# Key-query product formed in layer 0, value folding and GpSimd casting moved later: a two-layer cross-attention and expert kernel on eight cores

## The chip, the cores and the metric

The kernel runs on all 8 cores of one Trainium2 chip. Every core gets 128 of the 1024 tokens and its own copy of the context and of all weights, and no core talks to another. The metric is the device time of one execution in microseconds, which is that of the slowest core. A profile shows one execution. Cores differ, mostly by when their transfers land, so spans of one execution differ by some microseconds between cores.

## What is computed

```python
# x: (1, 1024, 128), ctx: (1, 6404, 128), all float32
x = x + (layernorm(x) @ W1.T + (ctx @ W2.T).sum(1) / 6404 + b)      # layer 0, mean over the context
x = x + moe0(layernorm(x))     # 8 experts 128->512->128 with gelu, top-1, times its gate
x = x + attention(layernorm(x), ctx)                                # layer 1, 16 heads of 64
x = x + moe1(layernorm(x))     # a shared and 8 routed gated experts, top-1

def attention(xn, ctx):
    Q, K, V = xn @ Wq.T + bq, ctx @ Wk.T + bk, ctx @ Wv.T + bv      # 1024 wide: 16 heads of 64
    p = softmax(Q K.T / 8)                                          # 6404 keys
    return (p V) @ Wo.T
```

Both kernels avoid forming K and V. Scores are (Wk_h.T (Wq_h xn + bq_h)) times the raw context, and the output uses Wv_h.T Wo_h, a 128x128 matrix for each head ("the folded values"), on the weighted mean of the raw context.

## The kernel before

The program is a row of blocks. In a block each engine (TensorE, VectorE, ScalarE, GpSimd and SyncE, which issues the DMAs) has its own instruction list, ordered by hand, with semaphores between them. A block ends when all five engines have come to its end; only then does any engine begin the next block.

**Layer 0** (`layer0_block`). `FirstLoads` issues all early DMAs on one queue: the tokens, the transposed context `ctxT` in 8 pieces (3.3 MB), the small layer 0 tensors, the layer 0 expert weights `up0` and `down0` in four parts each of 512 KB, then `wqT` and `wk` (512 KB each) with `bq`, `bk` and `bv`, then `wo` and `wv` (512 KB each), and last the context by tiles of 128 keys, `ctx_tiles`, in 8 pieces. As pieces of `ctxT` land, ScalarE casts them to fp16 (L358), VectorE sums them (L454) and GpSimd makes the fp16 rest (L343). The sum gives the context's mean and with it x (L399, L472). Then come a LayerNorm, the router (L406), a softmax over eight logits, and the eight experts (`up` L415, gelu L379, `down` L426, add L489). Between them TensorE does matmuls that nobody reads, `keep_warm` (L122). GpSimd's list in this block ends with `value_bias` (L346), which needs `bv`, and with casts of the first two pieces of `ctx_tiles` to fp16 (L351), which need those pieces.

**Attention** (`attention_block`) opens with TensorE folding the values of four head pairs (L594) and `keep_warm`, while VectorE and ScalarE do a LayerNorm; then transposition (L161), the rest of the folding, `query(0)` (L603), ScalarE adding the query bias (L785), `key_query(0)` (L609, L612), `value_bias_out` (L618), and ScalarE and VectorE cutting the result in an fp16 high part `q_h` (L789) and low part `q_l` (L879). Then the main loop over turns t begins. 104 of these are steps: 8 groups of two heads by 13 steps of four key tiles. Step t issues the score matmuls (L634, L635, L638: three fp16 products for one fp32 one). In group 0 ScalarE copies the scores out in two halves (L741) and VectorE keeps a running maximum in halves (L891); in steps 1 to 7 the next pair's query is made between them, with `query`, `add_query_bias`, `key_query`, `take_high` and `take_low`. After step 12 VectorE folds the maxima, TensorE turns them (L670), VectorE and ScalarE make the shift, and TensorE spreads it (L675). VectorE subtracts it from the scores of step t - 15 (L944), ScalarE takes the exponential (L759), GpSimd makes the fp16 rest (L857), and at t = 19 TensorE begins to weigh the context tiles with them (L659 to L661), 24 matmuls a step. So from turn 13 to turn 18 TensorE has scores only. The context rests `ctx_l` (L852) must be done before the first weighing. After the loop comes a block with layer 1's experts.

## Time and profile before

| | |
|---|---|
| device time, three runs | 386.22, 386.3, 386.5 us (median 386.3) |
| the profiled execution | 386.57 us |
| span of its slowest core (7) | 384.8 us; the others 379.2 to 383.7 us |
| TensorE busy on core 7 | 350.3 us, 91% |
| VectorE, ScalarE, GpSimd busy | 78%, 68%, 63% |

The span runs from a core's first instruction to its last; the profiled execution's time holds 1.8 us around it. TensorE's busy time includes the `keep_warm` matmuls and waits inside overlapping instructions, so a high share doesn't say that useful work filled it. Shares over the whole span hide that the first 55 us are a chain of short steps. In the rows, a line is that of the kernel before, and PEld is TensorE's weight load. The two passes of an fp32 matmul count as two instructions there.

### The profile page before, as it was taken

The page shows a single profiled execution, that of the slowest core. Times are in us where ns is not written, and L with a number is a line of the kernel's source. Part 1 is how long each engine was busy: PE and PEld are TensorE (multiplying, and loading weights), DVE is VectorE, ACT ScalarE, POOL GpSimd, SP SyncE. Part 2 cuts the span into 40 slices and gives each one's busy share as a digit, 9 for nine tenths or more (in the row PEclk, how much of TensorE's full clock was granted, in tenths as well). Part 3 has the DMA queues.
Part 4 walks back from the last instruction along what each step waited for, and adds up shares of the span by engine and source line. Part 5 has one row for each costly group of instructions (what it writes and reads, how often), then busy time and mean ns, then how long its engine had stood idle before and what let it go on. Part 6 is the DMA issues. An engine that isn't in the chain of part 4 may idle for free. (4 is left out here: it accounts for less than half of the span.)

```text
span 384.8 us, 10384 instructions; the slowest of 8 cores (379.2 to 384.8 us)
## 1 busy us (share of the span) xinstructions
PE 350.3 (91%) x4439; PEld 325.6 (85%) x4439; DVE 301.6 (78%) x412; ACT 261.5 (68%) x352; POOL 240.8 (63%) x156
## 2 busy tenths in 40 slices
PE   1289499987999999999999999999999999798997
PEld 1279487766999989989999999999999999698987
DVE  3762227889999989898989989898999989981553
ACT  3655267767878878786778778777868785982311
POOL 2650589005766767787788787766757677975500
PEclk9999889999999999999999999999999999989999
DMA  7999800600000000000000000000000006600000
GB/s 172 293 324 294 285 13 2 247 0 2 3 2 2 2 3 2 2 2 2 3 2 2 2 2 3 2 2 3 2 2 2 2 2 226 269 2 2 3 2 9
DMA packets 5727, 21.02 MB, mean 55 GB/s; under 512 B 1305, under 2 KB 1714, under 8 KB 5298
## 3 DMA queue, kind: packets, MB, share of 16 engines
q1 hardware_dynamic: 5682, 20.36, 16.3%
q8 instruction: 35, 0.57, 0.6%
q14 instruction: 10, 0.08, 0.1%
HBM read 20.30 MB, written 0.07 MB: 53 GB/s over the span
## 5 line engine op out<-in xcount | busy, mean ns | idle before, releaser
L857 POOL TENSOR_TENSOR score_ring<-score_ring 128x1024 f16<-128x1024 f32 (+1 forms) x100 | 186.0, 1864 | 86.9 <-ACT score_ring L759 86.6
L659 PE MATMUL pv<-ctx_h,score_ring 128*128 128x129 f16 x816 | 144.1, 221 | 0.4 <-POOL score_ring L857 0.3
L661 PE MATMUL pv<-ctx_h,score_ring 128*128 128x129 f16 x816 | 144.1, 220 | 0.0
L660 PE MATMUL pv<-ctx_l,score_ring 128*128 128x128 f16 x816 | 144.0, 219 | 0.0
L944 DVE TENSOR_TENSOR score_ring<-score_ring,side 128x1024 f32<-128x1024 f32 (+1 forms) x104 | 123.0, 1190 | 0.5 <-PE side L675 0.5
L749 ACT ACTIVATE score_ring<-scores 128x1024 f32<-128x1024 f32 (+1 forms) x91 | 91.7, 1007 | 42.4 <-issue 27.3
L759 ACT ACTIVATE score_ring<-score_ring 128x1024 f32<-128x1024 f32 (+1 forms) x104 | 107.2, 1036 | 15.8 <-DVE score_ring L944 14.8
L634 PE MATMUL scores<-region 128*128 128x256 f16 x408 | 111.3, 273 | 3.7 <-DVE running_max L902 2.5
L638 PE MATMUL scores<-region 128*128 128x256 f16 x408 | 111.2, 273 | 0.0
L635 PE MATMUL scores<-region 128*128 128x256 f16 x408 | 111.2, 273 | 0.0
L902 DVE TENSOR_TENSOR running_max<-scores,running_max 128x1024 f32<-128x1024 f32 x77 | 94.1, 1222 | 19.0 <-ACT score_ring L749 16.8
L660 PEld LDWEIGHTS pv<-ctx_l,score_ring 128*128 128x128 bf16 x816 | 80.4, 99 | 0.9
L659 PEld LDWEIGHTS pv<-ctx_h,score_ring 128*128 128x128 bf16 x816 | 80.0, 98 | 1.5 <-ACT score_ring L759 0.5
L661 PEld LDWEIGHTS pv<-ctx_h,score_ring 128*128 128x128 f16 x816 | 79.8, 98 | 0.0
L634 PEld LDWEIGHTS scores<-region 128*128 128x128 f16 x408 | 40.5, 99 | 9.3 <-DVE running_max L902 4.2
L638 PEld LDWEIGHTS scores<-region 128*128 128x128 f16 x408 | 39.9, 98 | 4.6
L635 PEld LDWEIGHTS scores<-region 128*128 128x128 f16 x408 | 39.9, 98 | 3.6
L343 POOL TENSOR_TENSOR region<-score_ring,region 128x896 f16<-128x896 f32 (+2 forms) x8 | 13.6, 1731 | 13.5 <-DVE region L153 7.7
L891 DVE TENSOR_TENSOR running_max<-scores,running_max 128x512 f32<-128x512 f32 x22 | 15.0, 691 | 4.1 <-ACT score_ring L741 4.1
L741 ACT ACTIVATE score_ring<-scores 128x512 f32<-128x512 f32 (+1 forms) x26 | 15.2, 589 | 3.0 <-PE scores L638 2.3
L1102 ACT ACTIVATE score_ring<-up_ps 128x512 f32<-128x512 f32 x9 | 5.4, 597 | 14.9 <-PE up_ps L1074 14.9
L1012 POOL TENSOR_TENSOR region<-region 128x512 f16<-128x512 f32 x9 | 9.1, 1043 | 8.5 <-DVE xT L153 8.5
(183 smaller groups left out, 366.7 us busy)
## 6 DMA issues: line engine op xcount, KB each, us to landing
ctx_raw<-in_up SPq DMA_DIRECT2D x1, 2304.0 KB, 8.8
region<-in_gate SPq DMA_DIRECT2D x1, 2304.0 KB, 10.9
region<-in_down SPq DMA_DIRECT2D x1, 2304.0 KB, 15.2
score_ring<-in_ctxT SPq DMA_DIRECT2D x5, 448.0 KB, 7.0
score_ring<-in_up SPq DMA_DIRECT2D x4, 512.0 KB, 13.4
score_ring<-in_down SPq DMA_DIRECT2D x4, 512.0 KB, 14.5
ctx_raw<-in_ctx_tiles SPq DMA_DIRECT2D x5, 384.0 KB, 15.0
ctx_raw<-in_ctx_tiles SPq DMA_DIRECT2D x3, 448.0 KB, 15.5
```

The lines of the kernel that those rows point to most:

```text
L634: nc.tensor.matmul(out, ops.ctxT_h[:, keys], ops.q_h[:, q], start=True, stop=False)
L635: nc.tensor.matmul(out, ops.ctxT_l[:, keys], ops.q_h[:, q], start=False, stop=False)
L638: last = nc.tensor.matmul(out, ops.ctxT_h[:, keys], ops.q_l[:, q], start=False, stop=True)
L659: nc.tensor.matmul(out, high(t)[:, p], ops.ctx_h[:, tile, 0:AUG], start=begin, stop=False, skip_group_check=True)
L660: nc.tensor.matmul(out[:, 0:D], high(t)[:, p], ops.ctx_l[:, tile, :], start=False, stop=False, skip_group_check=True)
L661: last = nc.tensor.matmul(out, low(t)[:, p], ops.ctx_h[:, tile, 0:AUG], start=False, stop=end, skip_group_check=True)
L741: nc.scalar.activation(slot(t)[:, i * BANK:i * BANK + w], bank(u)[:, 0:w], ACT.Copy).then_inc(evacuated, 1)
L749: nc.scalar.activation(slot(t)[:, 0:w], score_ps[t % 2][:, 0:w], ACT.Copy).then_inc(evacuated, units_of(s))
L759: nc.scalar.activation(slot(t)[:, 0:w], slot(t)[:, 0:w], ACT.Exp, scale=EXP_SCALE).then_inc(exp_done, 1)
L857: nc.gpsimd.tensor_tensor(low(t)[:, 0:w], slot(t)[:, 0:w], high(t)[:, 0:w], ALU.subtract).then_inc(rest_done, 1)
L902: nc.vector.tensor_tensor(running, scores, running, ALU.max).then_inc(max_done, units_of(s))
L944: nc.vector.tensor_tensor(by_tile, by_tile, spread(g).unsqueeze(1).to_broadcast([P, n, ROWS]), ALU.subtract).then_inc(shift_done, 1)
```

## The change

1. `wq` and `wk` (now laid out by pair, `wk` with `bk` as its 129th column) are loaded right behind `ctxT` and the small tensors and ahead of the layer 0 expert weights. `b1`, `bq`, `bk` and `bv` become one tensor `biases` and one DMA. `wo` and `wv` are loaded last.
2. In layer 0 TensorE multiplies the query weights with the key weights for all 16 heads (`multiply`, three thirds), in the place of 17 `keep_warm` matmuls, and ScalarE copies the products out (`take_product`): four copies between the root of the LayerNorm and the exponential, two between the loading of the gelu table and the first gelu.
3. In attention a query is now one product with the ready matrix: `query(p)` is two matmuls, and the bias is added while ScalarE and VectorE cut it in high and low. `add_query_bias` and `key_query` are gone. A new `key_bias` is made by eight narrow matmuls in the prologue.
4. Value folding and `value_bias_out` move out of the prologue to turns 14, 16 and 15. ScalarE's copies of the folded values move to turns 15 and 17.
5. GpSimd's layer 0 list loses `value_bias` and the two casts; all eight casts, the rests and `value_bias` are in attention, the casts behind that LayerNorm's `normed`. GpSimd's layer 0 list gains four narrow operations for the biases (`set_pairs`).
6. Each LayerNorm loses one VectorE instruction: ScalarE adds epsilon as the bias of its root.

```diff
@@ go_on
-        for dst, s, done in [(self.b1[:], src["b1"], self.b_loaded),
-                             (self.b2[:], src["b2"], self.b_loaded)]:
-            sp.dma_start(dst, s).then_inc(done, 16)
+        self.aw.load_queries(sp)
+        sp.dma_start(self.b2[:], src["b2"]).then_inc(self.b2_loaded, 16)
         for i in range(EXPERT_PARTS):
...
-        self.aw.load_queries(sp)
-        self.aw.load_values(sp)
...
             sp.dma_start(self.ctx[:, tile_piece(i), :], ctx_tiles[:, tile_piece(i), :]).then_inc(self.ctx_loaded[i], 16)
+        self.aw.load_values(sp)
@@ LayerNorm.vector
-        link(nc.vector.bn_aggr(self.mv[:], self.stats[:]))
-        nc.vector.tensor_scalar(self.rstd[:], self.mv[:, 1:2], EPS, None, ALU.add).then_inc(self.var_ready, 1)
+        nc.vector.bn_aggr(self.mv[:], self.stats[:]).then_inc(self.var_ready, 1)
+        dve.wait_ge(self.var_ready, 1)
         dve.wait_ge(self.rooted, 1)
@@ layer0_block, gpsimd
+                    set_pairs()
                     pool.wait_ge(ln1.ready, 1)
...
-            pool.wait_ge(first.aw.queries_loaded, 80)
-            nc.gpsimd.tensor_tensor(first.value_bias.rearrange("p (n t) -> p n t", t=TOK),
...
-            for i in CTX_HIGH_EARLY:
-                pool.wait_ge(first.ctx_loaded[i], 16)
-                nc.gpsimd.tensor_copy(ops.ctx_h[:, tile_piece(i), 0:D], first.ctx[:, tile_piece(i), :]).then_inc(first.ctx_high, 1)
@@ layer0_block, scalar
+            def take_product(third):
+                for i in range(2):
+                    act.wait_ge(multiplied[i], third + 1)
+                    cut = product_of(third_of(third), i)
+                    nc.scalar.activation(ops.key_query[:, cut], product_ps[third][i][:, 0:cut.stop - cut.start], ACT.Copy).then_inc(ops.product_taken, 1)
...
             ln1.scalar(act)
+            for third in range(2):
+                take_product(third)
             act.wait_ge(shifted, 1)
             nc.scalar.activation(ex[:], ex[:], ACT.Exp).then_inc(exped, 1)
 
             nc.scalar.activation(ops.table_warmer[:], ones[:, 0:1], ACT.Gelu)
+            take_product(2)
@@ layer0_block, tensor
+            def multiply(third):
+                pairs = third_of(third)
+                for pair in pairs:
+                    for i in range(2):
+                        cut = slice((pair - pairs[0]) * WK_W, (pair - pairs[0] + 1) * WK_W)
+                        done = nc.tensor.matmul(product_ps[third][i][:, cut], first.aw.wq[head_rows(i), pair_cols(2 * pair)],
+                                                first.aw.wk[head_rows(i), pair * WK_W:(pair + 1) * WK_W], start=True, stop=True)
...
-            keep_warm(nc, b2_ps, ones16, 22)
+            keep_warm(nc, b2_ps, ones16, 10)
+            pe.wait_ge(first.aw.queries_loaded, 32)
+            multiply(0)
+            multiply(1)
             ln1.tensor(pe)
-            keep_warm(nc, b2_ps, ones16, 5)
+            multiply(2)
...
-            keep_warm(nc, b2_ps, ones16, 17)
+            keep_warm(nc, b2_ps, ones16, 12)
@@ attention_block
-        QUERY_AT = range(1, PAIRS)
+        QUERY_AT = {1: 1, 3: 2, 5: 3, 7: 4, 9: 5, 10: 6, 11: 7}
+        QUERY_BK_AT = 2
+        FOLD_AT, VALUE_BIAS_AT = {STEPS + 1: 0, STEPS + 3: 1}, STEPS + 2
@@ attention_block, tensor
-            pe.wait_ge(aw.values_loaded, 32)
-            for pair in range(4):
-                fold_values(pair)
-            keep_warm(nc, pv_ps, ones16, 16)
+            pe.wait_ge(ops.pairs_set, 2)
+            make_key_bias(0)
+            keep_warm(nc, pv_ps, ones16, 4)
             ln2.tensor(pe)
-            fold_values(4)
             keep_warm(nc, pv_ps, ones16, 6)
-            pe.wait_ge(aw.queries_loaded, 80)
             pe.wait_ge(ln2.ready, 1)
+            pe.wait_ge(ops.product_taken, 6)
             query(0)
-            for pair in range(5, PAIRS):
-                fold_values(pair)
-            key_query(0)
-            value_bias_out()
-            pe.wait_ge(fold_taken, 4)
+            make_key_bias(1)
@@ attention_block, tensor, in turn t behind the scores
+                    if t in FOLD_AT:
+                        pe.wait_ge(aw.values_loaded, 32)
+                        fold_values(FOLD_AT[t])
+                    if t == VALUE_BIAS_AT:
+                        value_bias_out()
@@ attention_block, vector
+                if t == VALUE_BIAS_AT:
+                    dve.wait_ge(bias_full, 1)
+                    nc.vector.tensor_tensor(x[:], x[:], value_bias_ps, ALU.add).then_inc(bias_added, 1)
                 b = t - SHIFT_LAG
                 if 0 <= b < TOTAL:
                     subtract_shift(b)
```

## Rows read from the trace of the kernel before

**Rows 1.** All cores: span and granted clock, two of the eight

```profile
...
core 5: 379.2 us, clock 0.995
...
core 7: 384.8 us, clock 0.987
...
```

**Rows 2.** Core 5, line 634: score matmuls' weight loads, first and last start

```profile
...
L634 PEld LDWEIGHTS scores<-region x408: 95/98/181, 49.3 to 312.2; 128*128 128x128 f16 x136
...
```

**Rows 3.** Core 7, line 634: the same on the slowest core

```profile
...
L634 PEld LDWEIGHTS scores<-region x408: 95/98/181, 54.7 to 317.6; 128*128 128x128 f16 x136
...
```

**Rows 4.** Core 7, timeline, 32 to 62 us: start, us, engine, line, operation

```profile
...
38.17 1.95 PE L426 MATMUL down_ps<-score_ring,running_max 128*128 128x128 f32 x16
...
40.88 0.20 ACT L382 ACTIVATE table_warmer<-ones 128x1 f32<-128x1 f32 x1
43.85 1.75 POOL L351 CAST ctx_h<-ctx_raw 128x768 f16<-128x768 f32 x2 [3.20 <-DMA ctx_raw<-in_ctx_tiles]
...
45.94 0.29 DVE L138 BATCH_NORM_STATS2 ln_stats<-x 128x6 f32<-128x128 f32 x1 [5.44 <-PEq L306]
...
47.11 1.02 DVE L143 TENSOR_SCALAR scaled<-x,ln_mv,ln_rstd 128x128 f32<-128x128 f32 x1
...
51.65 0.75 PEld L594 LDWEIGHTS scores<-score_ring 64*128 64x128 f32 x12
...
52.98 2.03 PE L618 MATMUL side<-score_ring 128*128 128x128 f32 x16
53.43 9.79 POOL L852 TENSOR_TENSOR ctx_l<-ctx_raw,ctx_h 128x768 f16<-128x768 f32 x6
...
```

**Rows 5.** Core 7, windows: stretch, busy time by engine, clock, DMA share

```profile
...
46.00:55.00 9.00, 9.00 (x81) 8.06 (x82) 2.54 (x8) 4.02 (x8) 7.38 (x14) 0.71 0.16 64
...
```

**Rows 6.** Core 1, timeline of ScalarE, 39 to 60 us

```profile
...
41.55 0.20 ACT L382 ACTIVATE table_warmer<-ones 128x1 f32<-128x1 f32 x1
...
```

**Rows 7.** Core 7, timeline, 0 to 32 us: the end of layer 0's first half

```profile
...
20.74 1.39 PE L122 MATMUL b_ps<-ones 128*128 128x128 bf16 x22
...
22.21 1.28 ACT L368 ACT_TABLE_LOAD   x1
...
22.43 0.34 DVE L143 TENSOR_SCALAR region<-x,ln_mv,ln_rstd 128x128 f32<-128x128 f32 x1
...
22.83 0.33 PE L161 MATMUL turn_ps<-ident,region 128*128 128x128 f32 x1 [0.70 <-DVE region L143]
...
23.63 0.36 PE L406 MATMUL router_ps<-router,region 128*128 128x8 f32 x2 [0.19 <-DVE region L153]
...
24.72 1.28 ACT L370 ACT_TABLE_LOAD   x1
...
26.12 2.16 ACT L379 ACTIVATE running_max<-up_ps,b 128x128 f32<-128x128 f32 x8
...
26.61 1.17 PE L426 MATMUL down_ps<-score_ring,running_max 128*128 128x128 f32 x8 [0.73 <-ACT running_max L379]
...
```

**Rows 8.** Core 7, line 284: loads of layer 0's down weights, issue to landing

```profile
...
L284 SPq DMA_DIRECT2D score_ring<-in_down x4: 487/613/688, 9.9 to 13.6; - x4
...
DMA to landing us min/median/max: 11.6/14.5/20.3
```

**Rows 9.** Core 7, timeline of ScalarE, 54 to 112 us

```profile
...
57.51 0.36 ACT L785 ACTIVATE region<-side,bq 128x128 f32<-128x128 f32 x1
...
59.94 0.36 ACT L785 ACTIVATE region<-pv,bq 128x128 f32<-128x128 f32 x1
...
74.00 6.11 ACT L741 ACTIVATE score_ring<-scores 128x512 f32<-128x512 f32 x10 [0.29 <-PE scores L638]
...
```

**Rows 10.** Core 7, timeline of VectorE, 54 to 112 us

```profile
...
74.63 5.28 DVE L891 TENSOR_TENSOR running_max<-scores,running_max 128x512 f32<-128x512 f32 x8 [0.40 <-ACT score_ring L741]
...
87.55 1.21 DVE L944 TENSOR_TENSOR score_ring<-score_ring,side 128x1024 f32<-128x1024 f32 x1
...
```

**Rows 11.** Core 7, timeline of TensorE, 79.5 to 98 us

```profile
...
85.17 0.28 PE L675 MATMUL side<-diagonal,ones 128*128 128x256 bf16 x1
...
```

More of the change, by code:

```diff
@@ L328, in layer0_block, with product_of @@
         up_done, gelu_done, down_done, added = sem("up0_done"), sem("gelu0_done"), sem("down0_done"), sem("added0")
-        ln0 = LayerNorm(nc, ctx, "ln0", x, ident, turn_ps[:, 0:TOK], xT0, spare(5))
-        ln1 = LayerNorm(nc, ctx, "ln1", x, ident, turn_ps[:, TOK:2 * TOK], xT1, spare(6))
+        ln0 = LayerNorm(nc, ctx, "ln0", x, ident, eps, turn_ps[:, 0:TOK], xT0, spare(5))
+        ln1 = LayerNorm(nc, ctx, "ln1", x, ident, eps, turn_ps[:, TOK:2 * TOK], xT1, spare(6))
         block = ctx.enter_context(nc.Block())
         part = E // EXPERT_PARTS
+        pairs_cleared = sem("pairs_cleared")
+        multiplied = [sem(f"key_query_full{i}") for i in range(2)]
+        product_ps = [up_ps, down_ps, [linear_ps, b2_ps]]
+        third_of = lambda third: range(3 * third, min(PAIRS, 3 * third + 3))
+        def product_of(pairs, i):
+            return slice((i * PAIRS + pairs[0]) * WK_W, (i * PAIRS + pairs[-1] + 1) * WK_W)
         block.sync(first.go_on)
@@ L370, in _ @@
             nc.scalar.activation(ops.table_warmer[:], ones[:, 0:1], ACT.Gelu)
[L371 removed]
+            take_product(2)
+            act.wait_ge(first.aw.biases_loaded, 16)
             for e in range(E):
@@ L605, in key_query, with fold_values @@
-            def key_query(p):
-                pe.wait_ge(query_ready, p + 1)
-                for i in range(2):
-                    at = (head_rows(i), cols_of(p))
-                    nc.tensor.matmul(query_ps(p)[:, i * BANK:i * BANK + TOK], aw.wk[head_rows(i), pair_cols(2 * p)], ops.query[at], start=True, stop=True)
-                if p == 0:
-                    pe.wait_ge(bk_spread, 2)
-                nc.tensor.matmul(query_ps(p)[:, BANK + TOK:BANK + TOK + 2], ops.query[:, cols_of(p)], bk_pairs[:, 2 * p:2 * p + 2],
-                                 start=True, stop=True).then_inc(keyed, 1)
+            def fold_values(half):
+                if half:
+                    pe.wait_ge(fold_taken, 2)
+                for pair in range(4 * half, 4 * half + 4):
+                    for i in range(2):
+                        at = (head_rows(i), pair_cols(2 * pair))
+                        done = nc.tensor.matmul(fold_ps[i][:, pair % 4 * D:(pair % 4 + 1) * D], aw.wv[at], aw.wo[at], start=True, stop=True)
+                        if pair % 4 == 3:
+                            done.then_inc(folded_values[i], 1)
@@ new lines, in make_key_bias, with query @@
+            def make_key_bias(half):
+                for p in range(half * PAIRS // 2, (half + 1) * PAIRS // 2):
+                    heads = slice(2 * p % (HEADS // 2), 2 * p % (HEADS // 2) + 2)
+                    done = nc.tensor.matmul(key_bias_ps(half)[:, heads], aw.wk[:, p * WK_W:p * WK_W + D], ops.bq_pairs[:, 2 * p:2 * p + 2],
+                                            start=True, stop=True)
+                done.then_inc(key_bias_full, 1)
+            def query(p):
+                if p >= 3:
+                    pe.wait_ge(q_low, p - 1)
+                for i in range(2):
+                    done = nc.tensor.matmul(query_ps(p)[:, i * TOK:(i + 1) * TOK], key_query[:, head_product(2 * p + i)], xT, start=True, stop=True)
+                done.then_inc(query_full, 1)
@@ L615, in value_bias_out, with query_bk_out @@
+            def query_bk_out():
+                pe.wait_ge(ops.pairs_set, 4)
+                by_head = key_query[:].rearrange("p (h w) -> p h w", w=WK_W)
+                nc.tensor.matmul(bk_ps, ones[:], ops.bq_bk[:], start=True, stop=False)
+                nc.tensor.matmul(bk_ps, xT, by_head[:, :, D], start=False, stop=True).then_inc(bk_full, 1)
             def value_bias_out():
-                pe.wait_ge(first.bias_spread, 1)
+                pe.wait_ge(bias_spread, 1)
+                pe.wait_ge(q_low, PAIRS)
@@ L617, in value_bias_out @@
                 for pair in range(PAIRS):
-                    done = nc.tensor.matmul(side(1)[:, TOK:TOK + D], first.value_bias[:, pair * TOK:(pair + 1) * TOK], aw.wo[:, pair * D:(pair + 1) * D],
+                    done = nc.tensor.matmul(value_bias_ps, first.value_bias[:, pair * TOK:(pair + 1) * TOK], aw.wo[:, pair * D:(pair + 1) * D],
                                             start=pair == 0, stop=pair == PAIRS - 1)
```

224 lines of the change are left out of this document (126 added, 98 removed).

## The prediction

> **What bounds the kernel now.** I read the spans of all cores first, then the start of the main loop on each, then the timeline of core 7 from 0 to 62 us and from 74 to 98 us, and last one stretch of windows.
>
> The spans of one execution lie 5.6 us apart, 379.2 us on core 5 and 384.8 us on core 7 [rows 1]. The main loop's first score matmul loads its weights at 49.3 us on core 5 and at 54.7 us on core 7 [rows 2, 3]. That leaves 329.9 us on one core and 330.1 us on the other. So whatever makes core 7 late happens before the main loop, and no engine gives back any of it later. A microsecond won before the loop should be a microsecond of span, and the question of this change is how early the loop starts on the latest core.
>
> On core 7 two things lie ahead of the loop. First, layer 0 is done on ScalarE, its last engine but GpSimd, at 40.88 + 0.20 = 41.1 us, but GpSimd is still in its casts until 43.85 + 1.75 = 45.6 us, since it had waited 3.20 us for the context tiles, and VectorE starts the attention's LayerNorm at 45.94 us after 5.44 us of idle time [rows 4]. That is a wait of 4.5 us for work that the next LayerNorm does not need. Second, from there to the first scores it takes 54.7 - 45.9 = 8.8 us, a chain through LayerNorm, folding, two stages of query, and the value bias (its 16 matmul instructions start at 52.98 us and take 2.03 us) [rows 4]. TensorE's granted clock over 46 to 55 us is 0.71 [rows 5]: it sat still in the wait and ran part of this at 1.2 GHz, not 2.4.
>
> **The boundary.** With the casts and the value bias out of GpSimd's list, ScalarE's end sets the block's end. The latest core is then not core 7 but one like core 1, whose ScalarE ends layer 0 at 41.55 + 0.20 = 41.75 us [rows 6]. A block begins 0.35 us after its last engine (45.94 - 45.6 = 0.34) [rows 4]. If layer 0 cost nothing more, attention would begin at 42.1 us.
>
> **What layer 0 pays.** The price is in ScalarE's order, worked out on core 7 [rows 7].
> - TensorE starts its 22 warm matmuls at 20.74 us, 0.063 us each. Ten end at 21.4 us. Then it waits for the weights. They take the place in the queue of the first `up` and `down` part, of the same size. That `down` part was issued at 9.9 us and landed 11.6 us later, at 21.5 us [rows 8], behind two small loads that now come after. I take 21.5 us, with 21.0 and 22.5 us as ends.
> - A half-height fp32 product costs 0.75/6 = 0.125 us (12 instructions, two for each) [rows 4]. The first twelve take 1.5 us, to 23.0 us, and the transposition, at 22.83 us before, is 0.2 to 0.3 us late. The last four (0.5 us) fit between transposition and logits (22.83 to 23.63 us), where warm matmuls were.
> - ScalarE's four copies of 387 columns: 512 columns take 0.61 us (10 in 6.11) [rows 9], 128 take 0.27 us (8 in 2.16) [rows 7], so about 0.5 us each. They run from 22.4 us, when the first third is done, to 24.5 us. Before, the exponential's table was loaded right after the root, at 22.21 us, in the wait for the logits. Copies need no table, so the load now stands behind them: 24.5 to 25.8 us. The exponential (0.2) and the gelu's load (1.28) and its first use (0.2) end at 27.5 us, and two copies of 258 columns (0.39 us each, by the same two rows) at 28.3 us. The first gelu was at 26.12 us. That is 2.2 us; on core 1, whose TensorE is late with warm matmuls at this place, I take 2.4 us. Ends: 1.0 us (products ready earlier, loads overlapped) and 4 us.
>
> The trace has a table load at 1.28 us, and the gelu at 26.12 us starts 0.12 us after the second load ends at 24.72 + 1.28 = 26.00 us [rows 7]. The Trainium skill (ScalarE: Activation LUTs, What ACT_TABLE_LOAD costs) adds a drain of about 1380 ns to each switch of set. By the trace two loads cost what is in the sum. By the page both would be 1.4 us longer, and with them newly on the path the sum would come to 382.2 us. The row decides, and I see no drain there.
>
> The expert weights arrive 1.05 MB later. From the first `down` part's landing (21.5 us) to the last one's (13.6 + 20.3 = 33.9 us at the latest) 3.1 MB landed, 0.25 MB a microsecond [rows 8]. So the last part lands at 38.1 us. It is needed with the last two experts, at 38.17 us before [rows 4] and 40.4 us then. It is hidden, with 2 us to spare, and three small loads less help it. Attention then begins on the latest core at 41.75 + 2.4 + 0.35 = 44.5 us.
>
> **The prologue.** Statistics to normalising took 47.11 - 45.94 = 1.17 us [rows 4]; without the addition of epsilon (0.19 with its wait) 0.98 us. Normalising took 1.02 us here beside GpSimd's casts, and 0.34 us in layer 0 [rows 4, 7]. Now the casts wait for it, so 0.4 us. From transposition to the matmul that uses it: 23.63 - 22.83 = 0.80 us [rows 7]. Two full-height products: a quarter of the value bias's eight, 0.5 us [rows 4]. Two ScalarE copies of 128 columns, 0.55 us, and two VectorE operations on 128x128, 0.34 us each [rows 7], 0.7 us with the hand-over. Sum 3.9 us to where scores run freely. The narrow `key_bias` products (eight, under 0.25 us each) lie inside the LayerNorm and beside the two copies. The loop starts at 48.4 us on the latest core, against 54.7 us: **-6.3 us**. TensorE no longer sits still before it, so its clock should stay up.
>
> **Group 0.** Steps 1 to 7 had a period of 59.94 - 57.51 = 2.43 us [rows 9], with TensorE, ScalarE and TensorE again taking turns on the query. Steps without a query took two halves of 0.66 us on VectorE (8 in 5.28) [rows 10], 1.32 us. A step with a query now has VectorE at 1.32 + 0.68 = 2.0 us, ScalarE at 1.2 + 0.55 = 1.8 us and TensorE near that. Seven of these instead of seven at 2.43 us is **-2.5 us** with 0.4 us off for the extra turn 2. Ends: 0 and -4 us.
>
> **The first shift.** TensorE, with scores only, has room, but the order matters. Folding half the values (8 products, 1.0 us) fits in turn 14. In turn 15 the value bias (2.0 us) stands ahead of the spreading of the shift, at 85.17 us before [rows 11], and so that comes at 87.2 us in the same clock. VectorE reached its first subtraction at 87.55 us [rows 10], so the spreading is just in time and VectorE pays the addition, 0.3 us. But TensorE's next scores are 1.1 us late behind it, and ScalarE has two copies of 512 columns (1.2 us) more in turn 15, in a gap, and in turn 17, in none. VectorE was the bound here, and gets its inputs late once. I take **+1.8 us**; ends 0.3 us (the addition alone) and 4 us (TensorE's second folding and ScalarE's copies in a row behind 2.0 us of value bias).
>
> GpSimd: eight casts of 0.88 us and eight rests of 1.63 us (9.79/6) [rows 4] take 20.1 us from about 46 us, so it is done by 66 us, 68 us with the value bias. Turn 15 comes near 73 us (48.4 us, 21 us for group 0, 3 us for two turns). It is not on the path.
>
> Layer 1's LayerNorm gives another **-0.2 us**.
>
> **Sum.** -6.3 - 2.5 + 1.8 - 0.2 = -7.2 us on the profiled execution's 386.57 us: 379.4 us. The median before is 0.3 us lower, so 379.1 us.
>
> **Rivals.**
> - *The clock falls in layer 0* (0.11). TensorE is through with the first two experts' `up` at about 26 us (16 instructions of 0.127 us, as the value bias has, from 23.9 us). It waited 0.73 us for the gelu then [rows 7], and would wait 2.6 us now. Core 7's longest wait, 41.1 to 45.9 us, was followed by a stretch at 0.71 [rows 4, 5]. If 2.6 us is enough, the experts run at 1.2 GHz for a while; half of a 7 us stretch lost is 3.5 us: 382.6 us. Against it: TensorE has just had some 5 us of matmuls, and the row shows the fall only behind the longest wait. The Trainium skill (TensorE: Matmul & The Clock Gate, Part 1) has an idle array fall to 1.2 GHz and rise with activity, which would do this.
> - *The folding is the new wait* (0.15). The shift costs 4 us or more and group 0 gives little: 382.5 us.
> - *Layer 0 pays little* (0.08). The loads overlap, the weights are early, the shift costs 0.3 us: 376.3 us.
> - *The expert weights starve layer 0* (0.04), the one on the slower side. Their part lands at 38.1 us by the sum above, and each microsecond past 40.4 us ends layer 0 a microsecond later. It makes the kernel slower when it lands past 40.4 + 7.2 = 47.6 us, at half the rate shown: 388 us. Against it is a queue that ran at its rate throughout.
> - *No change* (0.02): the same mechanism at 47 us, which eats just the gain.
>
> The forecast has the rest, 0.60, and its own range is 377.2 to 381.5 us. Faster by over 0.2% (about what a measurement here can tell from no change) is all but the last two: 0.94; same 0.02; slower 0.04. The range that leaves out under 2 in 10 reaches to the second rival and to the third: 376.2 to 382.8 us.
>
> **What would show it.** GpSimd's list in layer 0 ends near 30 us, and VectorE's wait before the attention's LayerNorm is under 2.5 us on the latest core. The exponential's table load stands behind four copies, and the first gelu starts near 28.3 us on core 7. The loop starts at 47 to 48.5 us on all cores, with the clock at 1.00. Steps 1 to 12 take 20 to 21 us. The first subtraction of the shift comes at most 1 us later, counted from the end of group 0, and the first weighing 1 to 2 us later. The prediction is wrong if the queries' weights land past 22.5 us, if the clock falls between 26 and 29 us, or if the remaining time after the loop's start is not 329 us.

## The result, and the profile after

The changed kernel takes 379.75 us in the median of four runs (378.6 to 380.8), the kernel before 386.3 us on the same chip. The ratio is 0.983, with a 95% interval of 0.980 to 0.987: faster by 1.3 to 2.0%. The forecast was 379.1 us. Some executions of these kernels, of the kernel before too, run at a lower granted clock on one die or on both and take 400 us or more; the times given here are medians of the others, where a kernel has others.

The spans of the changed kernel's profiled execution, and its clock; the kernel before had 379.2 to 384.8 us here [rows 1]:

```profile
core 0: 377.8 us, clock 0.986
core 1: 371.6 us, clock 0.999
...
core 4: 378.8 us, clock 0.986
...
core 7: 371.3 us, clock 1.000
```

The spread has grown from 5.6 to 7.5 us. The mean of the eight spans fell by 6.8 us (381.5 to 374.7), the slowest core by 5.9 us (384.8 to 378.8, both rounded), and the slowest core is the time.

The boundary on core 4, now the slowest (start, us, engine, line, operation):

```profile
44.97 0.20 ACT L413 ACTIVATE table_warmer<-ones 128x1 f32<-128x1 f32 x1
...
45.47 0.29 DVE L140 BATCH_NORM_STATS2 ln_stats<-x 128x6 f32<-128x128 f32 x1 [0.87 <-PEq L310]
45.47 1.02 PE L665 MATMUL pv<-bq_pairs,score_ring 128*128 128x2 f32 x8 [0.59 <-PEq L310]
...
46.61 0.34 DVE L145 TENSOR_SCALAR scaled<-x,ln_mv,ln_rstd 128x128 f32<-128x128 f32 x1
...
47.08 4.02 POOL L909 CAST ctx_h<-ctx_raw 128x768 f16<-128x768 f32 x5 [1.16 <-issue]
...
48.73 1.71 PE L665 MATMUL side<-bq_pairs,score_ring 128*128 128x2 f32 x8
...
50.30 0.37 PE L702 MATMUL scores<-region 128*128 128x256 f16 x1
```

The wait of 5.44 us in front of the statistics [rows 4] is 0.87 us now, and the block begins 0.30 us after ScalarE's end. Normalising takes 0.34 us instead of 1.02. Statistics to scores took 8.8 us on core 7 before; here it is 4.6 us by the first weight load (line 702, at 50.09 us), and 3.7 us on the other seven cores.

Layer 0 on core 7 and, below it, the same place on core 3, answering to [rows 7]:

```profile
20.14 0.94 PE L422 MATMUL up_ps<-score_ring 64*128 64x129 f32 x12
...
21.11 0.88 ACT L381 ACTIVATE key_query<-up_ps 128x387 f32<-128x387 f32 x2 [0.26 <-PE up_ps L422]
...
21.68 0.33 PE L163 MATMUL turn_ps<-ident,region 128*128 128x128 f32 x1
...
22.77 1.28 ACT L398 ACT_TABLE_LOAD   x1
...
24.30 1.28 ACT L400 ACT_TABLE_LOAD   x1
...
26.23 1.15 ACT L410 ACTIVATE running_max<-up_ps,biases 128x128 f32<-128x128 f32 x4
```

On core 3, where the first gelu starts at 27.93 us:

```profile
28.44 1.48 PE L474 MATMUL down_ps<-score_ring,running_max 128*128 128x128 f32 x8 [1.89 <-ACT running_max L410]
29.72 1.91 PE L461 MATMUL up_ps<-region,score_ring 128*128 128x128 f32 x8
```

From the transposition to the first gelu it is 4.55 us on every core; it was 3.29 [rows 7]. TensorE waits 1.88 to 1.89 us for that gelu, on every core. On core 3 the next eight `up` instructions then take 1.91 us; at full speed eight take 1.06. Two windows of that stretch and two of the attention's start say why (stretch, busy time by engine, then the granted clock, DMA share and GB/s). First core 3:

```profile
27.00:36.00 9.00, 7.56 (x49) 7.26 (x50) 3.55 (x9) 5.38 (x20) 3.36 (x3) 0.81 0.99 319
```

Core 4, and core 7:

```profile
46.00:55.00 9.00, 8.72 (x54) 7.09 (x54) 3.07 (x10) 4.20 (x8) 7.92 (x9) 0.62 0.06 24
```

```profile
46.00:55.00 9.00, 9.00 (x85) 8.24 (x84) 7.64 (x16) 7.63 (x16) 9.00 (x9) 1.00 0.03 10
```

Read PE's busy time beside its count: core 4 and core 7 are both "busy", one with 54 instructions, the other with 85. The clock fell to 1.2 GHz in layer 0 on cores 0, 2, 3 and 5 (from between 29.1 and 30.0 us on), and at the attention's start on core 0 (from 49.9 to 53.3 us) and on core 4, twice as long:

```profile
47.50:54.30 6.80, 6.79 (x35) 5.41 (x32) 2.25 (x6) 2.13 (x6) 6.80 (x9) 0.50 0.01 5
```

The stages in us, with full clock and with the fall. "Group 1's first evacuation" is ScalarE's first copy of whole scores, right behind the last one of group 0; where a text below says "last evacuation of group 0", this is the point meant:

| stretch | before | after, full clock | after, clock fell |
|---|---|---|---|
| first gelu to ScalarE's end of layer 0 | 15.0 | 15.0 | 16.6 |
| statistics to first scores | 6.7 to 8.9 | 3.7 | 4.6 on core 4 |
| first scores to group 1's first evacuation ("group 0") | 26.2 | 22.2 | 23.9 on cores 0 and 4 |
| from there to the first weighing | 12.6 | 13.8 | 13.8 |
| from there to the end | 290.0 to 291.3 | 290.1 | 291.1, 291.0 on cores 0 and 4 |

So the fall cost 1.6 us in layer 0, 1.7 us in group 0, and on core 4 another 0.9 us in the prologue. The last row holds one more fall. On core 4, and about there on core 0, the clock is low again near the end of attention:

```profile
330.80:334.20 3.40, 3.20 (x27) 3.14 (x28) 3.38 (x3) 3.40 (x6) 2.23 (x3) 0.50 0.01 2
```

The cores that show this fall take 291.0 us or more over that row, and the others 290.2 us or less. In the kernel before it is on all cores but core 3, which takes 290.0 us. It costs the slowest core 1 us in both kernels, and no experiment here touches it.

In group 0 a step with a query takes 64.08 to 65.83 us on core 7, 1.75 us, VectorE being the bound:

```profile
64.08 0.60 DVE L947 SCALAR_TENSOR_TENSOR region<-pv,key_bias,region 128x128 f16<-128x128 f32 x2
64.59 1.32 DVE L966 TENSOR_TENSOR running_max<-scores,running_max 128x512 f32<-128x512 f32 x2
65.83 0.60 DVE L947 SCALAR_TENSOR_TENSOR region<-pv,key_bias,region 128x128 f16<-128x128 f32 x2
...
74.00 0.28 DVE L1063 TENSOR_TENSOR x<-x,pv 128x128 f32<-128x128 f32 x1
74.19 1.21 DVE L1019 TENSOR_TENSOR score_ring<-score_ring,side 128x1024 f32<-128x1024 f32 x1
```

### The profile page after: what moved, and what is told of

The parts are those of the page before. It is cut to its first block and busy times, and to the rows that moved or that the text cites. A ratio compares the mean times of both kernels' runs of the same rounds, so it can differ in the third digit from the quotient of the medians.

```text
span 378.8 us, 10385 instructions; the slowest of 8 cores (371.3 to 378.8 us)
## 1 busy us (share of the span) xinstructions
PE 348.7 (92%) x4425; PEld 326.5 (86%) x4425; DVE 301.9 (80%) x412; ACT 262.8 (69%) x358; POOL 241.3 (64%) x159
## 3 DMA queue, kind: packets, MB, share of 16 engines
q1 hardware_dynamic: 5250, 20.37, 16.6%
## 5 line engine op out<-in xcount | busy, mean ns | idle before, releaser
L819 ACT ACTIVATE score_ring<-scores 128x1024 f32<-128x1024 f32 (+1 forms) x91 | 91.7, 1008 | 41.8 <-issue 25.9
```

The source lines that it names most:

```text
L819: nc.scalar.activation(slot(t)[:, 0:w], score_ps[t % 2][:, 0:w], ACT.Copy).then_inc(evacuated, units_of(s))
```

## The experiments

**1. GpSimd's part alone.** The kernel before, with its late work moved behind attention's `ln2.normed`.

```diff
-            pool.wait_ge(first.aw.queries_loaded, 80)
-            (value bias, two casts)          in layer 0
+            pool.wait_ge(ln2.normed, 1)
+            (value bias, eight casts)        in attention
```

> The kernel before, with GpSimd's value bias and all eight casts of the context in the attention block behind its LayerNorm; nothing else of the change. Theory (the wait at the block boundary is most of the gain): attention's statistics start 0.3 us after ScalarE's end of layer 0, near 41 to 42 us on every core instead of 42.6 to 45.9 us, TensorE is still at 2.4 GHz, and the main loop starts 6.8 us later, as on core 5 before, so at 48 to 49 us on all cores; from there to the end 330 us as before. Ratio near 0.987 (381.3 us). Rival (the product made in layer 0 and the moved folding are most of the gain): the loop starts at 51 us or later, ratio 0.995 or above.

Measured: 380.2 us, ratio 0.985 (0.982 to 0.989). The statistics start 0.29 us after ScalarE on every core; group 0 keeps its 26.2 us. So the wait at the boundary was for GpSimd's late work, and this edit alone gives nearly all that the whole change gives. Statistics to scores took 6.4 us on five cores, but 7.4 to 9.4 on three. On those three TensorE waits for `wv`, which lands at 42.4 to 43.1 us; on core 6, the slowest, the granted clock is also 0.57 over 44 to 48 us:

```profile
42.77 1.16 PE L587 MATMUL scores<-score_ring 64*128 64x128 f32 x16 [1.72 <-DMA score_ring<-in_wv]
43.87 1.65 PE L122 MATMUL pv<-ones 128*128 128x128 bf16 x16
```

**2. Two casts back in layer 0.** The changed kernel with these.

```diff
+            for i in range(2):               behind the layer-0 rests
+                pool.wait_ge(first.ctx_loaded[i], 16)
+                nc.gpsimd.tensor_copy(ops.ctx_h[:, tile_piece(i), 0:D], ...)
```

> The kernel after, with the casts of the first two context pieces back at the end of GpSimd's list in layer 0. Theory (layer 0 is now so much longer that the first context pieces land about when it ends): the boundary costs 0 to 1.5 us, not the 4.5 us that it cost before; the latest core's attention starts at 45.5 to 46.5 us; ratio near 0.985. Rival (the casts cost their full wait here too): attention starts 3 us or more after ScalarE's end of layer 0, ratio 0.992 or above.

The clock of cores 4 and 5 was granted at 0.81 from 60 to 200 us in this kernel's profile, and all its times lie at 400 to 402 us; so its time says nothing of the edit, and the two ratios stay untested. On all cores the stage before can be read: the statistics start 0.29 us after ScalarE's end (42.16 to 42.45 us on core 0). With the queue as it is now, two casts are hidden in layer 0. The first context tile lands at 35.4 to 38.9 us here, and landed at 39.7 to 43.8 us in the kernel before, where `wo` and `wv` (1 MB) stood ahead of it in the queue and layer 0 was shorter.

**3. The exponential's table loaded early.** One column of exponential right behind the root of layer 0's second LayerNorm.

```diff
             ln1.scalar(act)
+            nc.scalar.activation(exp_warmer[:], ones[:, 0:1], ACT.Exp)
             for third in range(2):
```

> The kernel after, with one ScalarE activation of one column with the exponential right behind the root of layer 0's second LayerNorm, ahead of the product's copies. Theory (layer 0 pays for the exponential's table load, which stands behind the four copies): the load starts before the copies and the copies end near 1.3 us later than now or in part inside the wait for the products, the exponential follows them with no load between, and the first gelu is 0.5 to 0.8 us earlier counted from the transposition, since the wait for the first third (0.3 to 1.4 us) is filled. Rival (the load's place is free): the first gelu stays at 4.5 us behind the transposition.

Measured: 378.55 us, ratio 0.981 (0.977 to 0.985). ScalarE on core 0:

```profile
22.47 0.29 ACT L159 ACTIVATE ln_std<-ln_mv,eps 128x1 f32<-128x1 f32 x1 [2.96 <-DVE ln_mv L141]
22.78 1.28 ACT L396 ACT_TABLE_LOAD   x1
24.07 0.20 ACT L396 ACTIVATE exp_warmer<-ones 128x1 f32<-128x1 f32 x1
24.18 0.86 ACT L382 ACTIVATE key_query<-up_ps 128x387 f32<-128x387 f32 x2
```

The load fills a wait. Transposition to gelu is 3.95 to 4.26 us instead of 4.55, TensorE waits 1.29 to 1.54 us for that gelu instead of 1.89, and no core's clock falls in layer 0 (15.0 us on all eight). But it now falls at the attention's start on all eight, and group 0 takes 23.4 to 24.7 us. Of the 2.2 us that a core like core 0 wins in layer 0 (0.6 us ahead of the gelu and 1.6 us behind it), the time shows 1.2 us, and the intervals of the two kernels overlap.

**4. Warm matmuls ahead of the first gelu.** The changed kernel with 24 of them.

```diff
             up(1)
+            keep_warm(nc, turn_ps[:, 2 * TOK:], ones16, 24)
             down(0)
```

> The kernel after, with 24 more matmuls that nobody reads (1.4 us) on TensorE between the second expert's up and the first expert's down, where it waits 1.9 us for the gelu. Theory (the wait lets TensorE's clock fall): from the first gelu to ScalarE's end of layer 0 it takes 15.0 us on all eight cores, with the clock at 1.00 from 28 to 36 us, instead of 16.6 us on four of eight; the latest core gains up to 1.6 us. Rival (the clock falls for another reason, or the 1.6 us are a wait for expert weights): some cores still show 16.6 us.

Core 3 over the same stretch as above:

```profile
27.00:36.00 9.00, 8.46 (x84) 8.04 (x84) 4.68 (x11) 6.55 (x21) 4.57 (x4) 1.00 0.99 270
```

The clock is 1.00, against 0.81, and gelu to ScalarE's end 15.0 us on all eight cores: the 1.6 us are the clock's. At the attention's start it fell on five cores, and the time is 380.1 us (379.9, 380.1 and 382.1), ratio 0.987 (0.981 to 0.993), so the repair by itself bought nothing.

**5. A wider prologue.** Nine `keep_warm` for four, twelve in the place of the second half of `make_key_bias`, and that half in turn 4.

```diff
             query(0)
-            make_key_bias(1)
+            keep_warm(nc, pv_ps, ones16, 12)
```

> The changed kernel with its attention prologue fed differently: nine warm matmuls instead of four behind the first key_bias products, twelve warm matmuls behind the first query where the second half of the key_bias products stood, and that half moved to turn 4 of the main loop. Nothing is left out of the computation. Theory: the fall of TensorE's clock at 45 to 55 us, seen on cores 0 and 4 of the changed kernel, belongs to the narrow (128x2) products and the waits between them; with wide matmuls there instead, the clock stays at 1.00 over 44 to 54 us on all eight cores, group 0 takes 22.2 us (plus at most 0.3 us for the moved half) on every core instead of 23.8 us on two, and the slowest core is 1 to 1.6 us earlier: about 378.5 us against 379.75. The layer-0 fall stays (first gelu to ScalarE's end 16.6 us on some cores). Rival: the fall has another cause (the whole chip's load at that moment), the warm matmuls change nothing, two or more cores still show group 0 at 23.4 us or more, and the time is 379.5 to 380 us.

Group 0 is 23.0 us on all eight cores and the clock over 46 to 55 us 1.00: no fall, but the moved half costs 0.8 us, not the 0.3 us that I allowed. Cores 0, 1, 2 and 7 fell in layer 0, and they are the four slowest. 379.8 us, ratio 0.985 (0.981 to 0.989): the theory had the clock right and the time wrong. What the moved half costs every core, 0.8 us, is half of the 1.7 us that the fall had cost core 0.

**6. Experiments 3, 4 (with 14 warm matmuls) and 5 in one**, and all six copies of the product ahead of the exponential.

```diff
-            for third in range(2):
+            for third in range(3):
                 take_product(third)
             act.wait_ge(shifted, 1)
```

> The changed kernel with everything found so far: the exponential's table loaded right behind the root of layer 0's second LayerNorm, all three thirds of the product taken by ScalarE ahead of the exponential, fourteen warm matmuls before the first gelu, and the prologue of the experiment with wide matmuls (the second half of the key_bias products in turn 4). Nothing is left out of the computation. If both clock falls are gone and the table load is hidden: transposition to first gelu 3.4 to 3.7 us instead of 4.55, first gelu to ScalarE's end 15.0 us on all cores, group 0 at 22.2 to 22.5 us on all cores; the latest core is then the one whose transposed context lands last (about 0.9 us earlier than in the changed kernel, and 1.6 us less in the clock falls): 376.5 to 377.5 us. Rival: the clock falls somewhere anyway once TensorE's work is thin, and it is 378 to 379 us, no better than the version with the early table load alone (378.55).

Measured: 377.3 us (377.0, 377.3, 377.4 and 379.6), ratio 0.980 (0.976 to 0.985). Three of the four times lie where the theory had them; the profile is that of the fourth. In it first gelu to ScalarE's end is 15.0 us everywhere. Transposition to gelu is 3.4 to 4.3 us, not 3.4 to 3.7, and group 0 23.0 us on seven cores, not 22.2 to 22.5, since the moved half costs its 0.8 us here too. On core 0, the slowest, the context landed last (its last sum started at 19.9 us), and the clock fell from 47.7 us on in spite of the wide matmuls. On cores 4 and 5 the stretch after the first weighing is 293.9 us instead of 290.1 to 291.3, with a granted clock of 0.81 over 356 to 376 us.

**7. The order of the loads alone,** in the kernel before.

```diff
+        self.aw.load_queries(sp)
         for dst, s, done in [(self.b1[:], src["b1"], self.b_loaded),
 ...
-        self.aw.load_queries(sp)
         self.aw.load_values(sp)
```

> The kernel before with only the order of the loads changed: the query and key weights and the biases (five loads) issued ahead of the two bias loads and of all the expert weights. No work is moved. Theory (the one behind the prediction's sum): the expert weights have slack, so from the first gelu to the end of layer 0 it stays 15.0 us on all eight cores and nothing starts later; since the queue holds the same bytes, the time is that of the kernel before within 0.2%, 385.5 to 387 us; GpSimd's wait for the first context tile is about as before. Rival (the expert weights starve layer 0): some up or down part comes after its expert is due, ScalarE waits for it, and layer 0 takes over 15.5 us from the first gelu; the time goes up by the same amount.

384.3 us, ratio 0.997 (0.994 to 0.999). Gelu to ScalarE's end stays 15.0 us on seven cores. On core 1 it is 15.4: there the last `up` part comes just too late, the starving rival in small:

```profile
36.35 1.16 PE L415 MATMUL up_ps<-region,score_ring 128*128 128x128 f32 x8 [0.21 <-DMA score_ring<-in_up]
```

The small gain I had not expected. On core 4 the value bias runs at 29.2 us instead of 38.9, and the casts still wait for the context:

```profile
29.22 1.90 POOL L346 TENSOR_TENSOR score_ring<-ones,bv 128x1024 f32<-128x1024 f32 x1
41.94 0.82 POOL L351 CAST ctx_h<-ctx_raw 128x768 f16<-128x768 f32 x1 [10.82 <-DMA ctx_raw<-in_ctx_tiles]
```

GpSimd waited for these tiles before too, 3.20 us on core 7 [rows 4]. So it was their landing that set the boundary, and the value bias ahead of them cost nothing. They land earlier here (core 4: 1.1 us, core 7: 5.3 us, 1.7 us in the mean of the eight cores); why, with the same bytes in the queue, is open.

**8. The folding back in the prologue** of the changed kernel.

```diff
-        FOLD_AT, VALUE_BIAS_AT = {STEPS + 1: 0, STEPS + 3: 1}, STEPS + 2
+        FOLD_AT, VALUE_BIAS_AT = {}, STEPS + 2       load_values ahead of the context
             make_key_bias(0)
-            keep_warm(nc, pv_ps, ones16, 4)
+            fold_values(0)                           through score_ps
 ...
             query(0)
+            fold_values(1)
             make_key_bias(1)
+            pe.wait_ge(fold_taken, 4)
```

> The changed kernel with the value folding put back into the attention prologue (its sixteen products and four ScalarE copies of 512 columns, through the score banks), and its weights loaded ahead of the context tiles; the value bias stays in the first shift. Nothing is left out of the computation. Theory: folding in the shift costs part of the 1.3 us that the stretch from the last evacuation of group 0 to the end has grown (the value bias the rest), and in the prologue it costs more: 2.0 us of products and 2.4 us of copies on a path of 3.7 us. Statistics to loop grows by 2 to 2.5 us, the later stretch shrinks by 0.3 to 1.0 us, and the time is 380.8 to 382 us. Rival (the folding is the new wait of the shift): the later stretch shrinks by the whole 1.3 us and the prologue hides the products beside the LayerNorm, growing by under 1 us: the time is 379.5 us or less.

379.7 us, ratio 0.985 (0.982 to 0.989): the same as with the folding in the shift. Statistics to scores took 5.7 us (2.0 more), group 0 21.8 us (0.4 less), evacuation to weighing 13.5 us (0.3 less). At full clock that makes the move cost 1.4 us. But no core's clock fell behind the boundary, and against core 4 of the changed kernel, where it did, the same stages are 1.3 us shorter. The stages are as the theory had them, its time (380.8 us or more) is missed, and the rival's (379.5 us or less) as well. In layer 0 the clock fell on cores 0, 2 and 4.

**9. Experiment 8 with a repaired layer 0:** the edit of experiment 3, all six copies ahead of the exponential as in 6, and 14 `keep_warm` matmuls behind `up(1)`.

> The version with the value folding back in the prologue, with the layer-0 repairs added: the exponential's table loaded right behind the root of the second LayerNorm, all six copies of the product ahead of the exponential, fourteen warm matmuls ahead of the first gelu. Nothing is left out of the computation. In the version with the folding in the prologue the clock fell in layer 0 on three cores (1.6 us on each) and nowhere after it, and statistics to loop took 5.7 us, group 0 21.8 us. Theory: the falls are what ties the kernel to 379.7 us, not the folding's place; here no core falls in layer 0 (first gelu to ScalarE's end 15.0 us on all), group 0 stays at 21.8 us on all cores, the table load is worth 0.6 us more, and the time is 377.3 to 378.2 us, the best of all. Rival: with the folding in the prologue TensorE's slack only moves, group 0 falls on some core (23 us or more), and the time is 378.5 us or more, no better than the early table load alone (378.55).

377.6 us, ratio 0.9755 (0.9732 to 0.9778). The granted clock is 1.00 over 27 to 36 and over 46 to 55 us on all eight cores, group 0 21.8 us on all. The theory holds. The slowest cores, 2 and 7, are the ones whose context landed last.

**10. The folding in the shift, layer 0 repaired, both halves of `make_key_bias` first.**

```diff
             make_key_bias(0)
-            keep_warm(nc, pv_ps, ones16, 4)
+            make_key_bias(1)
 ...
             query(0)
-            make_key_bias(1)
+            keep_warm(nc, pv_ps, ones16, 14)
```

> The changed kernel with the same layer-0 repairs, the folding left in the first shift, and both halves of the key_bias products ahead of the attention's LayerNorm, with fourteen wide warm matmuls behind the first query in the second half's old place. Nothing is left out of the computation. Theory: the narrow products between the first query and the first scores are what goes ahead of the clock's fall; with wide ones there, statistics to loop stays at 3.7 us, group 0 is 22.2 us on all cores (the 0.8 us that the half cost in turn 4 is not paid), and the time is 376.8 to 377.8 us. Rival: the narrow products bring the fall wherever they stand, and here they come in a block of 2 us at the block's start: group 0 at 23.4 us or more on at least two cores, and 378.5 us or more.

377.8 us, ratio 0.9754 (0.9729 to 0.9780), and the spans lie within 1.6 us:

```profile
core 0: 374.8 us, clock 0.991
core 1: 373.2 us, clock 0.995
...
core 4: 373.4 us, clock 0.995
...
core 7: 373.3 us, clock 0.995
```

Here the rival's mechanism came: the clock over 44 to 48 us is 0.58 to 0.81 on seven cores. The time is the theory's all the same. Statistics to group 1's first evacuation is 26.9 to 27.2 us on these seven, and 25.9 at full clock in the changed kernel. There a fall of the same length cost 1.7 us on core 0 (27.55), and one twice as long 2.7 us on core 4 (28.55). So the falls here cost less by being short and by coming earlier, during the LayerNorm and the first query.

**11. GpSimd's part and the load order, nothing of the new query.** Experiment 1 with the loads of experiment 7.

> The kernel before with two parts of the change and nothing of the new query: GpSimd's value bias and eight casts moved into attention behind the LayerNorm, and the query and key weights loaded ahead of the experts'. The query is still computed in two stages in the main loop, the folding stands in the prologue. Theory: the part of the change that is left out here (products in layer 0, one-stage query, folding in the shift) buys 3 us in the prologue and 2.5 to 4 us in group 0 and pays 1.3 us at the gelu, up to 1.6 us of clock fall twice, and 1.3 us in the shift; on the slowest core these nearly cancel, so this kernel is within 0.3% of the changed one, 379.5 to 380.7 us, like the version with GpSimd's part alone (380.21): with GpSimd's list out of layer 0 the load order has nothing left to win. Rival: the earlier weights shorten the prologue, where the LayerNorm to loop time was 6.4 to 9.4 us from core to core, and it is 378.5 us or less.

381.0 us, a little over the range expected; the ratio, 0.984 (0.982 to 0.986), is the changed kernel's own. Statistics to scores is 6.4 to 6.5 us on every core: the rival is right that the early weights even out the prologue, and wrong on the time. No core's clock fell in layer 0 or behind the boundary. On three cores layer 0 is 0.2 to 0.4 us longer from the first gelu on, as on core 1 in experiment 7.

**12. One of eight value-bias products** on the kernel of experiment 10.

```diff
-                for pair in range(PAIRS):
+                for pair in range(1):
```

> The version with the key_bias products first, with seven of the value bias's eight products in the first shift left out (so the output lacks the contribution of seven head pairs' value bias); the addition on VectorE stays. This prices TensorE's share of the value bias by itself. From the start of the last evacuation of group 0 to the first weighing it took 13.8 us in this version and in the changed kernel, 12.6 us in the kernel before, and 13.5 us with the folding back in the prologue. Theory: the value bias's 1.75 us of products in turn 15 are the larger part of that growth, since they stand ahead of the spreading of the shift and of the next scores: without them the first subtraction comes 6.6 to 6.8 us and the first weighing 12.9 to 13.1 us after that evacuation, and the time is about 0.8 us shorter, 376.8 to 377.2 us. Rival: ScalarE's copies of the folded values and VectorE's addition are what shifts the weighing: the stretch stays at 13.6 us or more and the time at 377.5 to 378 us.

The output lacks seven of eight head pairs' value bias. The granted clock was 0.81 on all cores from 60 to 200 us and the times are 400 us and more, so neither side's numbers can be read. But cores 4 and 5 of experiment 2 ran this stretch at 0.81 too, with all eight products. From group 1's first evacuation to the first weighing they took 15.5 us, and here it is 13.9 us on every core; to the first subtraction it is 7.1 us in both. So at that clock the seven products are 1.5 us of the way to the weighing and nothing of the way to the subtraction. What they cost at full clock stays open.

## Why the prediction was right, and where it was not

The forecast (379.1 us, range 376.2 to 382.8) held, by its main mechanism: the wait at the boundary went, as experiment 1 shows by itself, and the remaining time behind the loop's start was as summed. That it came so close is in part luck, since several steps missed and their errors cancelled. Its steps:

- **Layer 0's price.** Predicted 2.2 us on core 7 and 2.4 us on the latest core. From the last context sum to the first gelu core 7 went from 8.4 to 9.6 us, 1.2 us more. The weights had landed at 19.4 us, and the products began right behind the warm matmuls, 3.5 us after that sum instead of the 3.8 us that I had. The four copies took 1.65 us, not 2.1, and from their end to the gelu it was 3.5 us, not 3.8. The order is as forecast: two table loads on the path, the first behind the four copies, 1.26 us more from transposition to gelu. On cores 0, 2, 3 and 5 the price was 2.2 to 2.5 us, since there the warm matmuls and the first products still ran slowly.
- **The clock in layer 0**, a rival with a chance of 0.11. It came on four of eight cores: the wait was 1.9 us, not 2.6, and cost 1.6 us, not 3.5. The sum had nothing for it. It is not in the time only because core 4, where it did not come, was slower still.
- **The boundary.** 0.30 us behind ScalarE (0.35 predicted). But the latest core was one that no row before could name: core 4, whose last context piece was summed at 20.1 us, 17.9 before. The boundary came at 45.5 us, 1.0 us over the 44.5 us that I had. Which core's context lands last changes from one execution to the next.
- **The prologue.** 3.9 us predicted, 3.7 measured. "Its clock should stay up" failed on cores 0 and 4. Together with the last point the loop began at 50.1 us on the slowest core, not 48.4: boundary and prologue gave 4.6 us, not 6.3. Over the eight cores it began at 45.2 to 50.1 us, where I had 47 to 48.5.
- **Group 0.** -2.5 us predicted. The step with a query takes 1.75 us, not 2.0, since VectorE's two query operations take 0.60 us, not 0.68, and overlap its maxima by 0.17 us: -4.0 us at full clock. On core 4 the fall took 1.7 of it back: -2.3.
- **The first shift.** +1.8 us predicted. Evacuation to first weighing grew by 1.2 us (12.6 to 13.8), the first subtraction by 0.2. By experiment 8 the folding is 0.3 us of it; how the rest divides between value bias, addition and copies is open.
- **The remaining time.** 328.7 us on the slowest core, 329 predicted.

On core 4: -4.6 - 2.3 + 1.2 - 0.2 = -5.9 us of span, where the sum had -7.2. The loop's late start is 1.7 us of the miss, the shift gave 0.6 back; group 0 came out near its number only because two errors in it met, a cheaper step and the fall of the clock.

The rivals of starving and of "no change" did not come: no row of the changed kernel has TensorE wait for a load in the experts. But my 2 us to spare were worked out for the last `down` part alone, which landed at 33.8 to 37.1 us, before the 38.1 us of my sum. The part that comes too late first is an `up` part: experiment 7, with its gelu at the old time, waits 0.2 us for one on core 1. "The folding is the new wait" is excluded by experiment 8.

Where did the rest of the change's gain go? Experiment 11, without the new query, ties with the whole change, although its stages are 2.8 us (prologue) and 4.0 us (group 0) longer. Between the slowest cores of the two, core 6 there and core 4 here, these 6.8 us are taken back by layer 0 (1.0 us), the shift (1.2 us), the fall at the attention's start (2.7 us), and the context, which landed 1.6 us later here by chance. On the mean core 2.7 us are left (377.4 against 374.7), though in two series. Experiments 9 and 10 remove the falls or part of their price and come to 377.6 and 377.8 us; experiment 6 has 377.3 us with a wider interval. The two beat the kernel before by 2.5%, and their intervals do not overlap with the changed kernel's, though that was measured in another series against the same kernel before. They differ in the place of the folding with its loads and in the prologue's filling, and tie. Whether the falls depend on the narrow products or on the whole load of TensorE in that stretch is not settled: with wide matmuls there it kept up on 15 of 16 cores (experiments 5 and 6), with narrow ones in a block on one of eight (experiment 10), and with the narrow ones and the folding's products on all sixteen (experiments 8 and 9).

## What to carry to other kernels

First look at what the engine that ends a stage is waiting for, and whether the next stage needs it: moving work that nobody waits for gave nearly all that the whole change with its rebuilt query gave. With eight cores, add up the stages for every core: a change that takes waits away also takes TensorE's work away, and its clock may fall on some cores and eat the gain there. An early table load and a few warm matmuls are cheap, but each has to be tried with the next thin stretch in view.

## What the runs showed of the hardware

- **The clock falls after short waits, and not on all cores.** A wait of 1.89 us in layer 0 was followed by 1.2 GHz on four cores and by full clock on the other four. The four are exactly those whose ten warm matmuls ahead of the products all had the slow form of the rows below. The kernels of experiments 2, 5 and 8 have the same wait, and with them it is 13 such cores, on which the clock fell every time, and 19 others, on which it never did. With a wait of 1.29 us (experiment 3) three such cores kept it. So which cores fall can be read 8 us ahead; why the two go together is not shown. The Trainium skill (TensorE: Matmul & The Clock Gate, Part 1) says that the array drops to the slower clock when idle and rises again with activity, and that the moment varies between runs; the trace agrees: the same layer 0 fell on cores 2 and 4 in experiment 2, on 0, 1, 2 and 7 in experiment 5, and on 0, 2 and 4 in experiment 8.
- **The granted clock is not the whole story.** On core 0 it reads 1.00 from 21 to 22 us, yet the warm matmuls there have the slow form. The line of the warm matmuls on core 0, then on core 7 (duration min/median/max in ns):

```profile
L124 PE MATMUL b_ps<-ones x10: 314/314/314, 21.1 to 22.0; 128*128 128x128 bf16 x10
```

```profile
L124 PE MATMUL b_ps<-ones x10: 219/219/219, 19.5 to 20.0; 128*128 128x128 bf16 x10
```

- **A table load costs its 1.28 us and no more.** In experiment 3 the exponential starts 0.01 us after the load ends (22.78 + 1.28 to 24.07 us). The Trainium skill (ScalarE: Activation LUTs, What ACT_TABLE_LOAD costs) adds a drain of about 1380 ns to each switch; no run here shows it. The 382.2 us that the prediction worked out with it count it twice, though the gelu's load was on the path before as well [rows 7]; with one new drain it is 380.8 us, an estimate from that page's figure.
- **VectorE slows beside GpSimd's casts.** Normalising 128x128 took 1.02 us beside them [rows 4] and 0.34 us now that they wait for it, in experiment 1 as well, where nothing else of the LayerNorm was changed.
